# A two-layer mixture kernel on one core: head, gate, second layer's input and last layer's weights in another order, low parts of the down weights on VectorE

## The chip, the core and the metric

The kernel runs on one core of one Trainium2 chip. The metric is the device time of one execution in microseconds, as the median of the runs. PE is TensorE (matmuls), DVE is VectorE, ACT is ScalarE, POOL is GpSimd, SP is SyncE, which here only issues DMAs.

## What is computed

`x` has the shape (2, 1024, 256) in f32: two batches of 1024 tokens. The first layer is a mixture, the second a plain two-matrix layer with a gelu; both are added to their input.

```
# layer 0, for each batch b with its index t
s_i   = relu(x @ share_wi[i]) @ share_wo[i]                    # i = 0, 1, 2
out_a = relu(x @ expert_wi[t])   @ expert_wo[t]
out_b = relu(x @ expert_wi[t+1]) @ expert_wo[t+1]
expert_out = out_a * wa + out_b * wb                           # wa, wb: softmax(gate_vecs / 0.1)
g     = softmax(relu([expert_out[0], s0[0], s1[0], s2[0]] @ gate_w1) @ gate_w2)   # from token 0
x     = x + expert_out*g0 + s0*g1 + s1*g2 + s2*g3
# layer 1, for each batch b with its index e
h     = gelu(x @ fc1_w.T + fc1_b)                              # 256 -> 1024
x     = x + [h @ fc2_w.T + fc2_b, h @ experts_w[e].T + experts_b[e]]   # 192 and 64 columns
```

The width is 256, the hidden width 1024.

## The kernel before

Matmuls run in a rounded 32-bit form (`f32r`). To keep the accuracy, every operand is split into a high part (a copy rounded to `f32r`) and a low part (the operand less its high part), and a product is three matmuls: high by high, high by low, low by high (`product`, L584 to L587). High parts are made by ACT, low parts by DVE and POOL.

The work is cut into 12 **passes** (`PASSES`), each one batch against one weight set: the three shares for both batches, the two experts of either batch, and the last layer for both batches (passes 10 and 11). A pass is four **steps** (`j` 0 to 3), each with 256 of the 1024 hidden units, so there are 48 steps. In a step the two 256 by 256 block matrices of the up projection are multiplied with seven block products instead of eight (P1 to P7), from sums of blocks of the weights (`weight_sums`, POOL) and of x (`X_T1` to `X_T4`). The results are put together by five DVE additions, `U2`, `U3`, `22`, `21` and `12` (`total`, L957). The hidden blocks 11, 22, 21 and 12 then get a high part (ACT, `high`) and a low part (DVE, `low`, L965 or L969), and go through the down projection with eight products (`down`). So a step has 7 + 8 products, 45 matmuls of 512 columns.

The loop over `it` is written out for each engine. In turn `it`, PE alternates the up products of step `it + 1` with the down products of step `it`. In this text "step `it`" is that turn: from the first P1 issued in it to the next one's.

Around this run, at fixed turns: the split of the next weight set, a part for each `j` (`UP_SPLIT`, `DN_SPLIT`; `up_high` and `down_high` on ACT, `up_low` L477 and `down_low` L483 on POOL), the gate of batch 0 (`gate_terms` on DVE, `gate_first` and `gate_second` on PE), the mixture (`MIX`, `MIX_EARLY`, `MIX_LATE`: ACT scales the third share, POOL adds x, made again from its two parts by `x_block`; DVE does three more multiply-adds), the block sums and parts of the new x (`X_SUMS`, `X_SPLIT`), and the transposition of the last layer's weights, which lie the other way in memory (`load_raw` issues 24 small DMAs for each `j`, at turns 33 to 37; `turn_up` and `turn_down` on DVE at turns 35 to 39). Each engine runs its list in order and waits on semaphores.

## Time and profile before

| | us |
|---|---|
| runs: median (lowest to highest, 3 runs) | 568.12 (567.9 to 569.92) |
| the profiled execution, its own time | 567.15 |
| its span | 565.4 |
| PE busy | 523.4 (93%) |
| DVE busy | 363.8 (64%) |
| ACT busy | 256.3 (45%) |
| POOL busy | 242.2 (43%) |

The span runs from the first to the last instruction; the execution's own time is 1.75 us longer. Busy shares are means over the whole span; stretches with different limits are told apart in the rows below. "L585" is line 585 of the kernel before. In a row of the timeline the part in square brackets says how long the engine had been idle and which instruction released it. The matmul rows of one product have three lines, L585, L586 and L587.

### The profile page before, as it was taken

What the parts mean: (1) busy time and instruction counts of PE and PEld (TensorE: products, weight loads), DVE (VectorE), ACT (ScalarE), POOL (GpSimd) and SP (SyncE); (2) the same over time, 40 slices, a digit from 0 to 9 for tenths busy, and PEclk for the clock granted to TensorE, in tenths of its full rate; (3) what the DMA queues carried; (4) which work ended last, traced back from release to release, by engine and by line L of the source; (5) the groups of instructions that cost most, each with busy time, mean ns of one, the idle gap of its engine ahead of it and who ended that gap; (6) DMA issues with size and microseconds to landing.
All of it is one profiled execution on the core that took longest, in us unless ns stands there. A gap on an engine that the chain in (4) does not pass through costs nothing.

```text
span 565.4 us, 6796 instructions
## 1 busy us (share of the span) xinstructions
PE 523.4 (93%) x2240; PEld 423.4 (75%) x2240; DVE 363.8 (64%) x542; ACT 256.3 (45%) x426; POOL 242.2 (43%) x244
## 2 busy tenths in 40 slices
PE   6899999999999999999899999899987786869995
PEld 4678888888888888888688888677865564647874
DVE  3795765656655656566766656777694494878652
ACT  4545334532444444533323435445543546366562
POOL 4758234520036456365220055677697751250100
PEclk8799999999999999999999999999997898889998
DMA  8640101310101412112100022624111520000013
GB/s 241 131 132 20 75 20 37 122 46 0 77 19 38 148 38 73 40 38 75 38 20 37 38 76 74 186 53 110 45 30 27 167 66 11 1 0 0 2 56 94
DMA packets 58296, 35.34 MB, mean 63 GB/s; under 512 B 33172, under 2 KB 53652, under 8 KB 58260
## 3 DMA queue, kind: packets, MB, share of 16 engines
q1 hardware_dynamic: 58260, 34.90, 21.6%
q8 instruction: 18, 0.29, 0.2%
q14 instruction: 18, 0.15, 0.1%
HBM read 26.49 MB, written 8.39 MB: 62 GB/s over the span
## 4 chain that ended last, share of the span: by engine, by line
PE 73%; DVE 10%; POOL 7%; issue 4%; ACT 4%; DMA 1%; SPq 0%; DVEq 0%; ACTq 0%; POOLq 0%
PE out_ps L585 13%; PE out_ps L587 12%; PE out_ps L586 12%; PE up_ps L585 12%; PE up_ps L587 11%; PE up_ps L586 11%; DVE u L957 2%; POOL x_lo L513 2%; POOL back L536 1%; DVE hid_lo L969 1%; DVE mix L1059 1%; DVE mix L1062 1%; DVE c L957 1%; DVE hid_lo L965 1%; DMA mix<-in_x_dram 1%
## 5 line engine op out<-in xcount | busy, mean ns | idle before, releaser
L585 PE MATMUL up_ps<-x_hi,wu_hi 128*128 128x512 f32 x336 | 137.3, 409 | 30.9 <-DVE u L957 25.1
L477 POOL TENSOR_TENSOR wu_lo<-stage_up,wu_hi 128x896 fp32r<-128x896 f32 x31 | 75.2, 2427 | 198.2 <-ACT wu_hi L781 198.2
L585 PE MATMUL out_ps<-hid_hi,wd_hi 128*128 128x512 f32 x384 | 152.1, 396 | 0.0
L587 PE MATMUL out_ps<-hid_hi,wd_lo 128*128 128x512 f32 x384 | 151.6, 395 | 0.0
L586 PE MATMUL out_ps<-hid_lo,wd_hi 128*128 128x512 f32 x384 | 151.3, 394 | 0.0
L957 DVE TENSOR_TENSOR c<-up_ps,u 128x512 f32<-128x512 f32 x144 | 99.3, 690 | 56.5 <-PE up_ps L587 53.6
L586 PE MATMUL up_ps<-x_lo,wu_hi 128*128 128x512 f32 x336 | 133.8, 398 | 0.0
L587 PE MATMUL up_ps<-x_hi,wu_lo 128*128 128x512 f32 x336 | 133.7, 398 | 0.0
L773 ACT ACTIVATE hid_hi<-c 128x512 fp32r<-128x512 f32 x120 | 76.0, 633 | 115.5 <-DVE c L957 113.7
L585 PEld LDWEIGHTS up_ps<-x_hi,wu_hi 128*128 128x128 f32 x336 | 64.7, 192 | 53.3 <-DVE u L957 33.2
L965 DVE SCALAR_TENSOR_TENSOR hid_lo<-c,hid_hi 128x512 fp32r<-128x512 f32 x120 | 94.6, 788 | 0.0
L585 PEld LDWEIGHTS out_ps<-hid_hi,wd_hi 128*128 128x128 f32 x384 | 73.8, 192 | 15.9 <-issue 0.3
L586 PEld LDWEIGHTS out_ps<-hid_lo,wd_hi 128*128 128x128 f32 x384 | 73.6, 192 | 15.7
L587 PEld LDWEIGHTS out_ps<-hid_hi,wd_lo 128*128 128x128 f32 x384 | 73.2, 191 | 15.7
L957 DVE TENSOR_TENSOR u<-up_ps,p_copy 128x512 f32<-128x512 f32 x48 | 33.0, 687 | 66.4 <-PE up_ps L587 61.4
L587 PEld LDWEIGHTS up_ps<-x_hi,wu_lo 128*128 128x128 f32 x336 | 64.9, 193 | 14.1
L586 PEld LDWEIGHTS up_ps<-x_lo,wu_hi 128*128 128x128 f32 x336 | 65.0, 193 | 12.3
L745 ACT COPY p_copy<-up_ps 128x512 f32<-128x512 f32 x48 | 28.2, 587 | 81.0 <-PE up_ps L587 78.8
L483 POOL TENSOR_TENSOR wd_lo<-stage_dn,wd_hi 128x512 fp32r<-128x512 f32 x32 | 42.7, 1335 | 19.4 <-ACT wd_hi L791 19.4
L965 DVE SCALAR_TENSOR_TENSOR hid_lo<-up_ps,hid_hi 128x512 fp32r<-128x512 f32 x40 | 27.6, 690 | 28.2 <-ACT hid_hi L773 28.1
L781 ACT CAST wu_hi<-stage_up 128x896 fp32r<-128x896 f32 x31 | 29.1, 938 | 18.7 <-POOL stage_up L473 18.7
L773 ACT ACTIVATE hid_hi<-up_ps 128x512 fp32r<-128x512 f32 x40 | 23.9, 598 | 29.9 <-PE up_ps L587 29.9
(106 smaller groups left out, 401.5 us busy)
## 6 DMA issues: line engine op xcount, KB each, us to landing
held_share<-spill SPq DMA_DIRECT2D x12, 512.0 KB, 2.7
stage_up<-in_L_cond_expert_wi_dram SPq DMA_DIRECT2D x32, 128.0 KB, 2.6
stage_dn<-in_L_cond_expert_wo_dram SPq DMA_DIRECT2D x16, 256.0 KB, 3.1
...
```

The costliest lines, as they stand in the source:

```text
L477: pool.tensor_tensor(wu_lo[:, j, :, :], stage_up[:, j, 1:8, :], wu_hi[:, j, :, :].bitcast(f32), ALU.subtract).then_inc(wu_ready, 1)
L483: pool.tensor_tensor(wd_lo[:, fs, :], stage_dn[:, fs, :], wd_hi[:, fs, :].bitcast(f32), ALU.subtract).then_inc(wd_ready, 1)
L513: pool.tensor_tensor(x_lo[:, b, op, :], x_whole_of(q, op), x_hi[:, b, op, :].bitcast(f32), ALU.subtract).then_inc(x_ready[q], 1)
L536: pool.tensor_tensor(third, third, whole, ALU.add).then_inc(part_done, 1)
L585: pe.matmul(ps, hi_w, hi_m, start=start, stop=False, skip_group_check=True)
L586: pe.matmul(ps, hi_w, lo_m, start=False, stop=False, skip_group_check=True)
L587: return pe.matmul(ps, lo_w, hi_m, start=False, stop=stop, skip_group_check=True)
L745: act.copy(p1_copy[:, :], up_ps[0][:, :]).then_inc(p1_saved, 1)
L773: act.activation(dst, src, ACT.Relu).then_inc(hi_done, 1)
L781: act.copy(wu_hi[:, j, :, :], stage_up[:, j, 1:8, :]).then_inc(wu_hi_done, 1)
L957: dve.tensor_tensor(out_[:, :], ps[:, :], other[:, :], ALU.add).then_inc(sum_done, 1)
L965: dve.scalar_tensor_tensor(out=hid_lo[:, n, :], in0=src[:, :], scalar=0.0, in1=hi, op0=ALU.max, op1=ALU.subtract).then_inc(hid_ready, 1)
```

## The change

1. **Head.** ACT's queue issues the first weights (`load_first`), and SP's queue the four pieces of x one behind the other. Step 0's up projection is done with eight plain block products (`first`) in place of seven, into four banks, so it needs no sums of blocks; the four sums of x are made later, for step 1. It reads its weights from the slot of `j` = 3.
2. **Last layer's weights.** They are loaded and transposed at turns 8 to 22 (`RAW_AT`, `TURN_AT`, `KEEP_AT`), kept in DRAM, and loaded like any other weight set at turns 34 to 38 and later.
3. **x.** Both batches' x are kept in DRAM at turns 1 and 7 (`keep_x`) and loaded back for the mixture, so POOL no longer makes them again from their parts there.
4. **Gate.** `gate_terms` of most passes move to the end of a turn; batch 1's last terms come from two one-column instructions (`token`) ahead of the evacuation. The relu of the gate moves from DVE to ACT, and the whole gate of batch 0 runs in turn 28, that of batch 1 in turns 39 and 40.
5. **Mixture and second x.** The mixture is at turns 29, 31, 33, 35 for batch 0 and cut into single multiply-adds over turns 40 to 42 for batch 1. The sums and parts of the new x are made one by one over turns 30 to 38 and 41 to 43, shared between DVE and POOL (`LOW_DVE`, `LOW_POOL`). In turn 43, PE's list is `last_operands`.
6. **Low parts.** `down_low` moves from POOL to DVE, to the end of the turn. The low part of hidden block 12 moves from DVE to POOL from turn 41 on (`last_low`). In the last layer block 11's low part stands behind two additions in place of ahead of them.

```diff
+    X_BATCH = [0, 1, 0, 1]
+    X_MADE = [[X_T1, X_T2, X_T3, X_T4], [X_B11, X_B21, X_B22, X_T2, X_T1, X_T3, X_T4],
+              [X_B11, X_B21, X_T1, X_B22, X_T2, X_T3, X_T4], [X_B11, X_T1, X_B22, X_T2, X_T3, X_B21, X_T4]]
+    LOW_DVE = [[X_T1, X_T2, X_T3, X_T4], [X_B11, X_B21, X_B22, X_T2, X_T1], [X_T3, X_T4], [X_T2, X_T3, X_B21]]
+    LOW_POOL = [[], [X_T3, X_T4], [X_B11, X_B21, X_T1, X_B22, X_T2],
+                [X_B11, X_T1, X_B22, X_T4]]
+    X_STEP = [1, J, L1_STEP, L1_STEP + J]
+
+    POOL_LOW = L1_STEP + 1
...
+        RAW_AT = [8, 11, 14, 17, 20]
+        TURN_AT = [10, 13, 16, 19, 21]
+        KEEP_AT = [11, 14, 17, 20, 22]
+
+        MIX = {29: 0, 31: 1, 33: 2, 35: 3}
...
+            def first(blk):
+
+                c, t = BLOCK[blk]
+                ps = [up_ps[0], up_ps[1], up_ps[2], aux_ps][USED.index(blk)]
+                for k in range(DK):
+                    w = 2 * k + c
+                    b, op = [[(0, X_B11), (0, X_B21)], [(1, 0), (0, X_B22)]][t][k]
+                    if blk == "11" and k == 0:
+                        pe.wait_ge(first_w, 1)
+                    if blk == "11":
+                        pe.wait_ge(first_x, k + 1)
+                    if blk == "22":
+                        pe.wait_ge(first_x, 3 + k)
+                    mm = product(ps[:, :], wu_hi[:, J - 1, w, :], wu_lo[:, J - 1, w, :], x_hi[:, b, op, :],
+                                 x_lo[:, b, op, :], k == 0, k == DK - 1)
+                mm.then_inc(up_done, 1)
...
+            def last_operands(it):
+
+                down(it, "11", 0)
+                down(it, "11", 1)
+                up(it + 1, "P1")
+                down(it, "21", 0)
+                down(it, "21", 1)
+                up(it + 1, "P6")
+                down(it, "22", 0)
+                up(it + 1, "P2")
+                down(it, "22", 1)
+                up(it + 1, "P7")
+                up(it + 1, "P5")
+                down(it, "12", 0)
+                up(it + 1, "P4")
+                down(it, "12", 1)
+                up(it + 1, "P3")
...
+                if it == X_STEP[3] - 1:
+                    last_operands(it)
+                    continue
...
+            def last_low(s):
+
+                n = ring(s, "12")
+                pool.wait_ge(hi_done, made_count(s, "12"))
+                pool.tensor_tensor(hid_lo[:, n, :], c12[:, :], hid_hi[:, n, :].bitcast(f32), ALU.subtract)\
+                    .then_inc(hid_pool, 1)
...
+            def load_first():
+                for k in range(DK):
+                    act.dma_start(stage_up[:, 0, 2 * k:2 * k + 2, :],
+                                  share_wi[0][k * P:(k + 1) * P, 0:2 * P].rearrange("p (f c) -> p f c", c=P))\
+                        .then_inc(up_loaded[0], 16)
+                act.dma_start(stage_dn[:, 0:2, :], share_wo[0][0:2 * P, :].rearrange("(f p) d -> p f d", p=P))\
+                    .then_inc(dn_loaded[0], 16)
...
-            def down_low(m, j):
-                fs = slice(2 * j, 2 * j + 2)
-                pool.wait_ge(wd_hi_done, set_count(m, j) + 1)
-                pool.tensor_tensor(wd_lo[:, fs, :], stage_dn[:, fs, :], wd_hi[:, fs, :].bitcast(f32),
-                                   ALU.subtract).then_inc(wd_ready, 1)
...
+            def down_low(m, j):
+                fs = slice(2 * j, 2 * j + 2)
+                dve.wait_ge(wd_hi_done, dn_count(m, j))
+                dve.tensor_tensor(wd_lo[:, fs, :], stage_dn[:, fs, :], wd_hi[:, fs, :].bitcast(f32),
+                                  ALU.subtract).then_inc(wd_ready, 1)
...
+            def token():
+
+                p = GATE_PASSES[1][-1]
+                b = PASSES[p][1]
+                dve.wait_ge(down_done, used_count(J * p + J - 1, "21"))
+                dve.wait_ge(out_taken[0], evacuated(0, p - 1))
+                for k in range(DK):
+                    dve.scalar_tensor_tensor(out=gate_token[:, k:k + 1], in0=out_ps[0][k][:, 0:1],
+                                             scalar=pair_w[:, b, 1:2], in1=mix[:, TB * b, k, 0:1], op0=ALU.mult,
+                                             op1=ALU.add).then_inc(token_done, 1)
...
+                for step in steps:
+                    if step == 0:
+                        dve.wait_ge(gate_step, GATE_STEPS * (b + 1))
+                        dve.wait_ge(held_in[n], 16 * 4)
+                        dve.scalar_tensor_tensor(out=s2, in0=s2, scalar=gate[:, b, 3:4], in1=whole, op0=ALU.mult,
+                                                 op1=ALU.add).then_inc(mix_part, 1)
+                    elif step == 1:
+                        if (b, o) == (1, 0):
+                            dve.wait_ge(mix_part, 2 * n + 1)
+                        else:
+                            dve.wait_ge(part_done, n + 1 - b)
+                        if t == 1:
+                            dve.wait_ge(out_taken[1], evacuated(1, GATE_PASSES[b][-1] if b else 5))
+                        dve.scalar_tensor_tensor(out=at, in0=at, scalar=gate[:, b, 0:1], in1=s2, op0=ALU.mult,
+                                                 op1=ALU.add).then_inc(mix_part, 1)
+                    elif step == 2:
+                        dve.wait_ge(mix_part, 2 * n + 1 + b)
+                        dve.scalar_tensor_tensor(out=at, in0=s0, scalar=gate[:, b, 1:2], in1=at, op0=ALU.mult,
+                                                 op1=ALU.add).then_inc(mix_part, 1)
+                    else:
+                        dve.wait_ge(mix_part, 2 * n + 2 + b)
+                        dve.scalar_tensor_tensor(out=at, in0=s1, scalar=gate[:, b, 2:3], in1=at, op0=ALU.mult,
+                                                 op1=ALU.add).then_inc(mix_step, 1)
...
+                if it < POOL_LOW:
+                    low(it, "12")
...
+                if it in DN_SPLIT:
+                    down_low(*DN_SPLIT[it])
```

The change moves instructions in each engine's list. The names are those of the rows: `up_ps`, `out_ps` are banks, `hid_hi`, `hid_lo` the parts of the hidden blocks, `wd_lo` the low part of the down weights.

DVE at the head. Before, the first addition of step 0 (`u2`) stands behind the last part of x:

```order
L1082 TENSOR_TENSOR back<-x_raw,out_ps00 128x512 [waits raw_kept]
L1082 TENSOR_TENSOR back<-out_ps11,back 128x512 [waits t_made0,x_turned]
L1086 TENSOR_TENSOR x_lo<-back,x_hi 128x512 [waits xhi_done0]
L1082 TENSOR_TENSOR back<-out_ps11,x_raw 128x512
L1086 TENSOR_TENSOR x_lo<-back,x_hi 128x512 [waits xhi_done0]
L1082 TENSOR_TENSOR back<-out_ps01,back 128x512 [waits t_made0]
L1086 TENSOR_TENSOR x_lo<-back,x_hi 128x512 [waits xhi_done0]
L1078 TENSOR_TENSOR x_lo<-out_ps11,x_hi 128x512 [waits xhi_done0]
L1086 TENSOR_TENSOR x_lo<-back,x_hi 128x512 [waits xhi_done0]
L957 TENSOR_TENSOR u2<-up_ps1,p1_copy 128x512 [waits up_done,p1_saved]
```

After, in the same place:

```order
L1283 TENSOR_TENSOR back<-x_raw,out_ps00 128x512 [waits raw_kept]
L1286 TENSOR_TENSOR back<-out_ps11,back 128x512 [waits t_made0]
L1288 TENSOR_TENSOR back<-out_ps11,x_raw 128x512
L1291 TENSOR_TENSOR back<-out_ps01,back 128x512 [waits t_made0]
L1135 SCALAR_TENSOR_TENSOR hid_lo<-up_ps0,hid_hi 128x512 [waits hi_done]
L1301 TENSOR_TENSOR wd_lo<-stage_dn,wd_hi 128x512 [waits wd_hi_done]
L1266 TENSOR_TENSOR x_lo<-back,x_hi 128x512 [waits xhi_done0] x2
L1135 SCALAR_TENSOR_TENSOR hid_lo<-up_ps1,hid_hi 128x512 [waits hi_done]
L1266 TENSOR_TENSOR x_lo<-back,x_hi 128x512 [waits xhi_done0] x2
L1135 SCALAR_TENSOR_TENSOR hid_lo<-up_ps2,hid_hi 128x512 [waits hi_done]
L1125 TENSOR_TENSOR u2<-up_ps1,p1_copy 128x512 [waits up_done,p1_saved]
```

The sums of x stand together, the low parts of step 0's hidden blocks are taken straight from the banks, and the first low part of the down weights and the low parts of the sums stand between them.

DVE at the end of turn 6 and the start of turn 7, in which a weight set is split. Before:

```order
L957 TENSOR_TENSOR c12<-up_ps2,u2 128x512 [waits up_done]
L965 SCALAR_TENSOR_TENSOR hid_lo<-c21,hid_hi 128x512 [waits hi_done]
L957 TENSOR_TENSOR u2<-up_ps1,p1_copy 128x512 [waits sum_done,up_done,p1_saved]
L965 SCALAR_TENSOR_TENSOR hid_lo<-c12,hid_hi 128x512 [waits hi_done]
L965 SCALAR_TENSOR_TENSOR hid_lo<-up_ps0,hid_hi 128x512 [waits hi_done]
L957 TENSOR_TENSOR u3<-up_ps1,u2 128x512 [waits sum_done,up_done]
```

After:

```order
L1125 TENSOR_TENSOR c12<-up_ps2,u2 128x512 [waits up_done]
L1135 SCALAR_TENSOR_TENSOR hid_lo<-c21,hid_hi 128x512 [waits hi_done]
L1301 TENSOR_TENSOR wd_lo<-stage_dn,wd_hi 128x512 [waits wd_hi_done]
L1125 TENSOR_TENSOR u2<-up_ps1,p1_copy 128x512 [waits sum_done,up_done,p1_saved]
L1135 SCALAR_TENSOR_TENSOR hid_lo<-c12,hid_hi 128x512 [waits hi_done]
L1135 SCALAR_TENSOR_TENSOR hid_lo<-up_ps0,hid_hi 128x512 [waits hi_done]
L1125 TENSOR_TENSOR u3<-up_ps1,u2 128x512 [waits sum_done,up_done]
```

One instruction, `wd_lo`, has come in ahead of the next turn's `u2`; there are 32 such in the program, and each has gone from POOL's list.

DVE at the end of turn 39 and the start of turn 40, where batch 1's gate runs. Before:

```order
L957 TENSOR_TENSOR u2<-up_ps1,p1_copy 128x512 [waits sum_done,up_done,p1_saved]
L969 TENSOR_TENSOR hid_lo<-c12,hid_hi 128x512 [waits hi_done]
L1032 TENSOR_SCALAR gate_hid<-zeros,aux_ps 128x128 [waits gate_up]
L1032 TENSOR_SCALAR gate_hid<-zeros,aux_ps 128x128
L969 TENSOR_TENSOR hid_lo<-p1_copy,hid_hi 128x512 [waits hi_done]
L957 TENSOR_TENSOR u3<-up_ps1,u2 128x512 [waits sum_done,up_done]
L957 TENSOR_TENSOR c22<-up_ps2,u3 128x512 [waits sum_done,up_done]
L957 TENSOR_TENSOR c21<-up_ps1,u2 128x512 [waits up_done]
L1038 TENSOR_REDUCE gate_max<-aux_ps 128x1 [waits gate_logits]
L1040 TENSOR_SCALAR gate_bias<-gate_max 128x1 [waits gate_step]
L969 TENSOR_TENSOR hid_lo<-c22,hid_hi 128x512 [waits hi_done]
```

After:

```order
L1139 TENSOR_TENSOR hid_lo<-c21,hid_hi 128x512 [waits hi_done]
L1301 TENSOR_TENSOR wd_lo<-stage_dn,wd_hi 128x512 [waits wd_hi_done]
L1218 TENSOR_REDUCE gate_max<-aux_ps 128x1 [waits gate_logits]
L1220 TENSOR_SCALAR gate_bias<-gate_max 128x1 [waits gate_step]
L1125 TENSOR_TENSOR u2<-up_ps1,p1_copy 128x512 [waits sum_done,up_done,p1_saved]
L1225 TENSOR_REDUCE gate_sum<-gate_exp 128x1 [waits gate_exp_done]
L1227 RECIPROCAL gate_inv<-gate_sum 128x1 [waits gate_step]
L1229 TENSOR_SCALAR gate<-gate_exp,gate_inv 128x4 [waits gate_step]
L1152 SCALAR_TENSOR_TENSOR mix<-out_ps10,pair_w,mix 128x512 [waits out_taken1,down_done]
L1152 SCALAR_TENSOR_TENSOR mix<-out_ps11,pair_w,mix 128x512
L1139 TENSOR_TENSOR hid_lo<-c12,hid_hi 128x512 [waits hi_done]
L1125 TENSOR_TENSOR u3<-up_ps1,u2 128x512 [waits sum_done,up_done]
```

The two wide instructions on `gate_hid` are gone from DVE, the maximum has moved ahead of `u2`, the softmax behind it, and half of the evacuation (`mix<-out_ps10` and `out_ps11`) from ahead of `u2` to behind the softmax.

## Rows read from the trace of the kernel before

**Rows 1.** Stretches A:B, length, busy us (count) of PE, PEld, DVE, ACT, POOL; PEclk, DMA share, GB/s.
```profile
0.00:22.12 22.12, 14.97 (x54) 11.30 (x54) 10.92 (x17) 9.79 (x16) 11.59 (x24) 0.77 0.78 197
22.12:268.00 245.88, 245.44 (x1081) 202.53 (x1080) 155.53 (x240) 109.16 (x184) 111.53 (x113) 1.00 0.20 61
74.20:155.80 81.60, 81.60 (x361) 67.59 (x360) 49.33 (x77) 33.17 (x56) 22.04 (x24) 1.00 0.16 52
268.00:310.94 42.94, 41.09 (x181) 33.71 (x180) 29.26 (x43) 14.84 (x25) 6.67 (x7) 1.00 0.09 31
310.94:407.69 96.75, 93.94 (x414) 76.60 (x413) 66.18 (x103) 44.99 (x75) 54.02 (x50) 1.00 0.31 85
407.69:454.97 47.28, 37.08 (x136) 28.85 (x135) 30.05 (x41) 20.12 (x32) 36.01 (x34) 0.86 0.27 67
454.97:507.50 52.53, 39.12 (x144) 29.27 (x143) 38.70 (x53) 27.63 (x44) 20.07 (x15) 0.87 0.08 20
507.50:551.09 43.59, 43.53 (x197) 35.05 (x198) 29.64 (x46) 26.47 (x46) 2.30 (x3) 1.00 0.06 19
551.09:565.40 14.31, 8.25 (x41) 6.07 (x39) 3.51 (x5) 3.35 (x6) 0.00 (x0) 0.82 0.32 93
```

**Rows 2.** Timeline of even steps, DVE and PE: start us, us, instruction [idle <-releaser].
```profile
127.50 0.69 DVE L957 TENSOR_TENSOR u<-up_ps,p_copy 128x512 f32<-128x512 f32 x1 [2.17 <-PE up_ps L587]
...
129.28 0.39 PE L585 MATMUL up_ps<-x_hi,wu_hi 128*128 128x512 f32 x1
...
130.16 0.69 DVE L957 TENSOR_TENSOR u<-up_ps,u 128x512 f32<-128x512 f32 x1
...
132.00 0.39 PE L585 MATMUL up_ps<-x_hi,wu_hi 128*128 128x512 f32 x1
...
134.85 0.68 DVE L965 SCALAR_TENSOR_TENSOR hid_lo<-c,hid_hi 128x512 fp32r<-128x512 f32 x1
...
145.65 1.00 DVE L1025 SCALAR_TENSOR_TENSOR gate_part<-gw,spill,gate_part 128x256 f32<-128x256 f32 x2
```

**Rows 3.** Timeline of PE in the head.
```profile
7.60 2.29 PE L652 MATMUL out_ps<-ident,mix 128*128 128x128 f32 x8 [2.56 <-DMA mix<-in_x_dram]
...
10.39 0.64 PE L585 MATMUL up_ps<-x_hi,wu_hi 128*128 128x512 f32 x1
```

**Rows 4.** Timeline of PE at the stall of step 38, and of POOL before it.
```profile
431.83 0.79 PE L585 MATMUL up_ps<-x_hi,wu_hi 128*128 128x512 f32 x1 [4.20 <-DVE u L957]
...
422.97 4.24 POOL L513 TENSOR_TENSOR x_lo<-mix,x_hi 128x512 fp32r<-128x512 f32 x3
```

**Rows 5.** Timeline of SP's DMA queue: two issues of x, one raw load.
```profile
0.75 0.97 SPq L288 DMA_DIRECT2D mix<-in_x_dram  x2
...
2.75 0.94 SPq L288 DMA_DIRECT2D mix<-in_x_dram  x2
...
362.32 3.86 SPq L355 DMA_DIRECT2D spill<-in_L_cond_fc_w_dram  x8
```

**Rows 6.** Instructions by line and shape: count, busy us, mean ns, idle before.
```profile
L965 DVE SCALAR_TENSOR_TENSOR hid_lo<-c,hid_hi 128x512 fp32r<-128x512 f32 x120 | 94.6, 788 | 0.0
...
L483 POOL TENSOR_TENSOR wd_lo<-stage_dn,wd_hi 128x512 fp32r<-128x512 f32 x32 | 42.7, 1335 | 19.4 <-ACT wd_hi L791 19.4
...
L1073 DVE TENSOR_TENSOR x_lo<-back,x_hi 128x512 fp32r<-128x512 f32 x4 | 2.6, 678 | 0.0
```

**Rows 7.** Timeline of DVE, then of POOL, in step 32.
```profile
358.27 2.39 DVE L965 SCALAR_TENSOR_TENSOR hid_lo<-c,hid_hi 128x512 fp32r<-128x512 f32 x1
...
358.00 2.11 POOL L477 TENSOR_TENSOR wu_lo<-stage_up,wu_hi 128x896 fp32r<-128x896 f32 x1 [1.05 <-ACT wu_hi L781]
```

**Rows 8.** Timeline of DVE, the gate terms at the start of step 24.
```profile
270.72 2.71 DVE L1025 SCALAR_TENSOR_TENSOR gate_part<-gw,mix,gate_part 128x256 f32<-128x256 f32 x2
```

**Rows 9.** Timeline of ACT, the tables around batch 1's exponential.
```profile
466.85 1.28 ACT L854 ACT_TABLE_LOAD   x1
468.14 0.26 ACT L854 ACTIVATE gate_exp<-aux_ps,gate_bias 128x4 f32<-128x4 f32 x1
```

824 lines of the change are left out of this document (464 added, 360 removed).

## The prediction

> **What bounds the kernel now.** I read the shares of the engines first: PE 93% busy, DVE 64%, POOL 43%. Then the busy time by stretches [rows 1]. The eight steps from 74.20 to 155.80 us take 81.60 us, all of it PE: an even step is 10.20 us, 45 matmuls at 0.227 us each. Nothing in the change touches that number but by making someone late. So I cut the span into the head (22.12 us until turn 0 begins), 47 steps that would take 47 x 10.20 = 479.4 us, and the tail after step 46 (14.31 us). What is over is 565.40 - 22.12 - 479.4 - 14.31 = 49.6 us, and the stretches say where: steps 0 to 23 245.88 - 244.8 = 1.1; steps 24 to 27 42.94 - 40.8 = 2.1; steps 28 to 36 96.75 - 91.8 = 4.95; steps 37 to 39 47.28 - 30.6 = 16.7; steps 40 to 42 52.53 - 30.6 = 21.9; steps 43 to 46 43.59 - 40.8 = 2.8. The granted clock is 1.00 in the even stretches and 0.86 and 0.87 where 38.6 us are lost, 0.77 in the head: long waits also cost clock.
>
> Then the timelines. In an even step [rows 2] `u2` starts at 127.50 and PE's P7, which waits for it, at 129.28: `u2` ends at 128.19, 1.1 us ahead. `u3` ends at 130.85 and P4 starts at 132.00, again 1.1. DVE had been idle 2.17 us before `u2`. So DVE can take 2.17 + 1.1 = 3.3 us more between two steps before PE waits. In the head PE waits for x's second half, 2.56 us, and its first product starts at 10.39 [rows 3]; step 0's 21 matmuls would be done 4.8 us later, at 15.2, and turn 0 starts at 22.12, so 6.9 us go to waits and clock between them. At the stall of step 38 PE waits 4.20 us for `u`; POOL stood in x's low parts (4.24 us for three) with the weights' split queued behind them, and DVE waits for both [rows 4].
>
> **The head.** The second pair of x issues now starts at 2.75 us, behind a pair of weight loads, the first at 0.75 [rows 5]. With the weights on ACT's queue, the second pair starts at about 1.75, 1.0 earlier. If what follows moves with it, the transposes start at 6.6 instead of 7.60 and the first product at 9.4 instead of 10.39 [rows 3]. Step 0's up projection is then 24 matmuls (before 21) with no wait between them: the last hidden banks need only x's parts, which DVE has by then. 24 x 0.227 = 5.4 us, to 14.8. At half clock they would take 10.9, to 20.3. I add 0.9 for a start at half clock: 15.7, against 22.12, a gain of 6.4 (bounds 1.8 and 7.3). DVE's list then holds 11 instructions from the sums to the last low part of the hidden blocks, 11 x 0.68 = 7.5 us at most, before the first `u2`. With x's parts done by about 10.6, they end by 18.1, and P7 of step 1 would come at 15.7 + 6 x 0.68 = 19.8: hidden.
>
> **The low parts of the down weights.** On POOL they are 32 x 1.335 = 42.7 us, on DVE 32 x 0.68 = 21.8 by the nearest row, a subtraction with the same operands' kinds [rows 6]. They stand where DVE waits 2.17 us, so in an even split step they cost nothing: 0.68, and 1.00 for a pair of gate terms where POOL is quiet [rows 2], is under 3.3. In turn 16 two transposes, at about 0.68 each, and gate terms meet them: 3 x 0.68 + 1.0 = 3.0, just under; I allow 0.3. In steps 0 to 2 there is no turn of slack: the low part starts at 135.45 - 135.40 = 0.05 into the next step by [rows 2], ends at 0.73, and the down product that reads it would start at 0.68. That is 0.1 a step, and in step 1 POOL's x sums stand in the way, 1.1 more. With the 1.1 that is there already, steps 0 to 23 get 2.3 over. SP's raw loads (0.48 us an issue, 3.86 for eight [rows 5], so 24 are about 11.6) have three steps for each and the weights are loaded three steps ahead: nothing.
>
> DVE and POOL can stop each other. In step 32 `hid_lo` took 2.39 us in place of 0.68: POOL's `wu_lo` ran from 358.00 to 360.11 and DVE's ended 0.55 later [rows 7]. Over all 120 such instructions the mean is 788 ns [rows 6], 0.11 over, 12.7 us in all, nearly all hidden. The move takes 42.7 us of such POOL work out and puts 21.8 in on DVE, so I count no further loss in even steps; bounds: none, and a whole POOL instruction (2.11) for each of the 28 that are not in the first steps, 59 us. I take the lower end, since POOL has little left: 22.04 us over four split steps is 5.5 a step, without the low part 4.2 of 10.20 [rows 1]. The Trainium skill (SBUF — State Buffer, Who interferes with whom) says that a VectorE instruction with two SBUF inputs and a GpSimd one that reads SBUF exclude each other for a whole instruction; the row agrees, and it speaks against this move, as the new instruction has two such inputs. By that rule alone the third rival below is open.
>
> **Steps 24 to 27.** `gate_terms` stood ahead of `u2` and took 2.71 us [rows 8] behind an evacuation. It goes to the turn's end without POOL work beside it. 2.1 becomes 0.
>
> **Steps 28 to 36.** The gate of batch 0 is one turn now and its matmuls stay: 0.9. The four mixtures are three multiply-adds of 0.79 each (the mean of [rows 6]), 2.4, or 3.1 with the low part: 3.1 of 3.3. With POOL's `wu_lo` ahead of `hid_lo` they come out 0.3 to 0.5 late: 1.5 for four. 2.4 in place of 4.95.
>
> **Steps 37 to 39.** The x sums and parts are spread, two POOL instructions a turn: 4.2 + 2 x 1.3 = 6.8 of 10.20, so the chain of [rows 4] is gone. I leave 1.5 of 16.7: batch 1's gate, and one port wait.
>
> **Steps 40 to 42.** DVE's work: an even step is 49.33 / 8 = 6.2 us [rows 1]. Step 40 adds a low part 0.7, an evacuation 1.4, four multiply-adds 3.2 and the small gate steps, about 1: 12.5. Step 41: five multiply-adds 3.95, a low part 0.7, less one `hid_lo` that POOL has: 10.2. Step 42: four multiply-adds 3.2, three x parts 2.0, less one: 10.8. In all 33.5 against 30.6: 2.9 over, and 2.1 for port waits and clock make 5.0 in place of 21.9. The exponential needs two table loads of 1.28 us around it [rows 9]; they lie behind the gate's maximum, and hidden block 12 and `u3` after them have about that much slack. The bounds are 0 (the 3.3 us of slack take it all) and 21.9. The row shows the exponential 0.01 us behind the load's end. The Trainium skill (ScalarE: Activation LUTs, What ACT_TABLE_LOAD costs) puts a switch at about 2.66 us with a drain; by it two switches would cost 2.8 more here. The trace does not show that in its 1.28.
>
> **Steps 43 to 46.** Turn 43's order waits for x's last block, 0.6, and 0.2 for POOL's `hid_lo`; the rest stays: 3.1 in place of 2.8. The tail stays 14.3.
>
> **The sum.** 15.7 + 479.4 + (2.3 + 0 + 2.4 + 1.5 + 5.0 + 3.1 = 14.3) + 14.3 = 523.7 us of span. The profiled execution's own time is 1.75 over its span (567.15 against 565.40), so 525.5 us. It stood 1.0 under the median of the runs (568.12), so 525.5 may be that much low.
>
> **Rivals.**
> 1. *DVE becomes the bound in the last stretch.* Over turns 39 to 43 it is full, its list is in order, and each wait for ACT's gelu or POOL's third share stops all behind it. If in each of four steps it loses two POOL instructions of 1.3, that is 10.4, with about 1 of clock: 525.5 + 11.4 = 537. For it: DVE work above is 33.5 of 30.6. Against: many instructions were cut so that they need not wait.
> 2. *The waits vanish nearly whole.* Slack takes steps 40 to 42 (-5.0), the mixtures and the start cost nothing (-3.5): 517. For it: 3.3 us of slack at each step. Against: clock after any stall.
> 3. *Slower.* The place is DVE at a turn's end in the 28 split steps: `wd_lo` and three `hid_lo` each wait for a POOL instruction of 1.3. 4 x 1.3 + 0.68 = 5.9, over 3.3 by 2.6, x 28 = 73: 598. It decides from a loss of 42.6 / 28 = 1.5 a step. Against: POOL runs 4.2 of 10.20 us, and the 120 `hid_lo` lose only 0.11 on average now.
> 4. *The head gains nothing*, since x lands when it did and the clock is at half: 20.3 in place of 15.7, 530. For it: PEclk 0.77 there. It is inside the range.
>
> **How the numbers follow.** The forecast has 0.55, with its own range from 519 to 532; rival 1 0.20, rival 2 0.10, rival 3 0.03, rival 4 0.12. The range reaches to rivals 1 and 2: 516 to 538. A measurement of this kernel can tell about 0.5% (2.8 us) from no change. All cases but rival 3 are over 5% faster: faster 0.96, same 0.01, slower 0.03.
>
> **What would show it.** Right: turn 0's first matmul near 15.7; even steps of 10.20 with `wd_lo` at 0.68 in DVE's old gap; no PE wait at steps 24, 37, 38; a granted clock of 1.00 up to step 40; PE waits of 5 us in steps 40 to 42, released by DVE's `u`. Wrong: `wd_lo` far over 0.68, steps of more than 10.3 in the middle (a port cost), stalls in steps 28 to 36 released by a late load back from DRAM, or 10 us and more lost after step 39.

## The result and the profile after

The changed kernel takes 536.43 us (median of 4 runs, 536.29 to 536.59) beside 568.62 of the kernel before on the same chip (567.9 to 569.92): 0.9432 of it, 95% interval 0.9412 to 0.9451, so 5.5 to 5.9% faster. The forecast was 525.5 with a range from 516 to 538. The sign and the range held; the point was 10.9 us too low, and outside the forecast's own narrower range, 519 to 532.

From the page of the changed kernel: busy time by engine, PE and its granted clock in 40 slices of the span, and two of the costliest groups of instructions.

```profile
span 534.6 us, 6856 instructions
...
PE 512.8 (96%) x2243; PEld 417.6 (78%) x2243; DVE 387.2 (72%) x565; ACT 256.2 (48%) x427; POOL 206.2 (39%) x212
...
PE   7998999999999999999999999999799999779996
...
PEclk9999999999999999999999999999799999999999
...
L1125 DVE TENSOR_TENSOR c<-up_ps,u 128x512 f32<-128x512 f32 x141 | 97.3, 690 | 52.7 <-PE up_ps L661 49.1
...
L1135 DVE SCALAR_TENSOR_TENSOR hid_lo<-c,hid_hi 128x512 fp32r<-128x512 f32 x117 | 96.0, 821 | 1.5 <-ACT hid_hi L908 1.5
```

PE went from 93 to 96% of the span and DVE from 64 to 72%; PE's row has one dent at slice 29, where its clock dips too, and one near the end. The same cuts as in [rows 1], now of the changed kernel (microseconds, then busy time and instructions of each engine, granted clock, DMA):

```profile
0.00:16.56 16.56, 13.85 (x57) 11.40 (x57) 8.15 (x13) 9.41 (x16) 7.01 (x16) 1.00 0.86 224
16.56:265.88 249.32, 246.73 (x1082) 202.08 (x1080) 178.40 (x272) 109.58 (x185) 92.82 (x101) 1.00 0.32 89
265.88:306.86 40.98, 40.98 (x182) 33.71 (x180) 29.84 (x46) 14.85 (x25) 4.29 (x5) 1.00 0.12 39
306.86:407.80 100.94, 96.43 (x414) 78.12 (x413) 79.14 (x109) 47.13 (x80) 51.22 (x48) 0.97 0.32 105
407.80:439.09 31.29, 31.29 (x141) 25.71 (x139) 22.75 (x37) 17.92 (x29) 20.02 (x21) 1.00 0.28 93
439.09:476.61 37.52, 31.95 (x141) 25.53 (x139) 35.91 (x48) 25.92 (x42) 17.52 (x12) 1.00 0.09 28
476.61:521.60 44.99, 43.64 (x198) 35.03 (x196) 30.17 (x43) 28.09 (x49) 12.00 (x11) 1.00 0.06 18
521.60:534.60 13.00, 7.98 (x41) 5.97 (x39) 2.82 (x4) 3.34 (x6) 1.29 (x1) 0.97 0.35 102
```

The excess of a step is its length over 10.20 us. Each row's excess stands beside the forecast's; for the head and the tail it is the whole length. Turn 43 of the changed kernel begins with down products (`last_operands`), and the cut stands at the first of them.

| stretch | before | forecast | measured |
|---|---|---|---|
| head | 22.1 | 15.7 | 16.6 |
| steps 0 to 23 | 1.1 | 2.3 | 4.5 |
| steps 24 to 27 | 2.1 | 0 | 0.2 |
| steps 28 to 36 | 4.95 | 2.4 | **9.1** |
| steps 37 to 39 | 16.7 | 1.5 | 0.7 |
| steps 40 to 42 | 21.9 | 5.0 | 6.9 |
| steps 43 to 46 | 2.8 | 3.1 | 4.2 |
| tail | 14.3 | 14.3 | 13.0 |

The gain is where it was expected: 5.6 us in the head, 16.0 in steps 37 to 39 and 15.0 in steps 40 to 42. Which part of the change brings how much within a stretch was not measured: the experiments below are about what the forecast missed, and none takes a whole part back. Most of the miss, 6.7 of 10.9 us, is steps 28 to 36, and 6.50 us of those 9.1 are one step, 34. Its timeline in the changed kernel (start, duration, engine, line, operation; idle time before it and its releaser in brackets; SPq is SP's queue):

```profile
361.42 0.95 DVE L1301 TENSOR_TENSOR wd_lo<-stage_dn,wd_hi 128x512 fp32r<-128x512 f32 x1
362.29 1.28 DVE L1212 SCALAR_TENSOR_TENSOR gate_part<-gw,spill,gate_part 128x256 f32<-128x256 f32 x2
...
362.40 0.38 SPq L307 DMA_DIRECT2D stage_dn<-in_L_cond_expert_wo_dram  x1
...
363.66 0.33 SPq L450 DMA_DIRECT2D spill<-held_share  x1
...
368.91 0.72 ACT L950 ACTIVATE spill<-spill,gate 128x512 f32<-128x512 f32 x1 [3.03 <-DMA spill<-held_share]
...
370.19 1.37 DVE L1135 SCALAR_TENSOR_TENSOR hid_lo<-c,hid_hi 128x512 fp32r<-128x512 f32 x1 [1.53 <-ACT hid_hi L908]
...
375.08 2.21 POOL L540 TENSOR_TENSOR wu_lo<-stage_up,wu_hi 128x896 fp32r<-128x896 f32 x1 [1.05 <-ACT wu_hi L918]
...
375.40 2.45 DVE L1260 SCALAR_TENSOR_TENSOR mix<-spill,gate,mix 128x512 f32<-128x512 f32 x1
377.77 0.68 DVE L1125 TENSOR_TENSOR u<-up_ps,p_copy 128x512 f32<-128x512 f32 x1
...
378.50 0.80 PE L659 MATMUL up_ps<-x_hi,wu_hi 128*128 128x512 f32 x1 [3.78 <-DVE u L1125]
```

Follow it in time. On DVE the gate terms of turn 32 stand behind the new `wd_lo` and end at 363.57. SP, which waits first for `wd_lo` (the load at 362.40) and then for the gate terms, issues the third mixture block's load back at 363.66. ACT stands 3.03 us on it, with the high parts of two hidden blocks behind; DVE stands 1.53 for the first of them. The turn's end then holds a `wd_lo` and three multiply-adds, the last of which takes 2.45 us beside POOL's `wu_lo`, and `u` is ready at 378.45. PE waits 3.78 us for it, and the next five us run at half clock, 0.43 us a matmul in place of 0.23.

So after the first run there were two theories. **Late load**: step 34 comes from the load back and what it holds up. **DVE too full**: it comes from `wd_lo` on DVE, which the mixtures leave no room for. And for steps 40 to 42, whether DVE's own work is over, as forecast, or its waits for GpSimd.

### The profile page after: what moved, and what is told of

It is laid out like the page before. It is cut to its first block, busy times and chain, and to the rows that moved or that the text cites. A ratio compares the mean times of both kernels' runs of the same rounds, so it can differ in the third digit from the quotient of the medians.

```text
span 534.6 us, 6856 instructions
## 1 busy us (share of the span) xinstructions
PE 512.8 (96%) x2243; PEld 417.6 (78%) x2243; DVE 387.2 (72%) x565; ACT 256.2 (48%) x427; POOL 206.2 (39%) x212
## 4 chain that ended last, share of the span: by engine, by line
PE 76%; DVE 9%; issue 3%; ACT 1%; DMA 1%; SPq 0%; DVEq 0%; ACTq 0%
PE out_ps L659 13%; PE out_ps L661 13%; PE out_ps L660 13%; PE up_ps L659 12%; PE up_ps L661 12%; PE up_ps L660 12%; DVE hid_lo L1139 1%; DVE c L1125 1%; DVE wd_lo L1301 1%; DVE hid_lo L1135 1%; DVE mix L1252 1%; DVE u L1125 1%; DVE x_lo L1266 1%; PE aux_ps L784 1%; DMA spill<-held_share 1%
## 5 line engine op out<-in xcount | busy, mean ns | idle before, releaser
L661 PE MATMUL out_ps<-hid_hi,wd_lo 128*128 128x512 f32 x384 | 149.9, 390 | 0.0
L659 PE MATMUL up_ps<-x_hi,wu_hi 128*128 128x512 f32 x335 | 133.1, 397 | 11.8 <-DVE u L1125 10.3
L1125 DVE TENSOR_TENSOR c<-up_ps,u 128x512 f32<-128x512 f32 x141 | 97.3, 690 | 52.7 <-PE up_ps L661 49.1
L660 PE MATMUL up_ps<-x_lo,wu_hi 128*128 128x512 f32 x335 | 131.2, 392 | 0.0
L661 PE MATMUL up_ps<-x_hi,wu_lo 128*128 128x512 f32 x335 | 131.0, 391 | 0.0
L908 ACT ACTIVATE hid_hi<-c 128x512 fp32r<-128x512 f32 x117 | 74.0, 633 | 106.5 <-DVE c L1125 105.1
L1135 DVE SCALAR_TENSOR_TENSOR hid_lo<-c,hid_hi 128x512 fp32r<-128x512 f32 x117 | 96.0, 821 | 1.5 <-ACT hid_hi L908 1.5
L661 PEld LDWEIGHTS up_ps<-x_hi,wu_lo 128*128 128x128 f32 x335 | 63.3, 189 | 13.4
L660 PEld LDWEIGHTS up_ps<-x_lo,wu_hi 128*128 128x128 f32 x335 | 63.4, 189 | 12.4
L1125 DVE TENSOR_TENSOR u<-up_ps,u 128x512 f32<-128x512 f32 x47 | 32.3, 687 | 8.1 <-PE up_ps L661 7.2
```

The source lines that it names most:

```text
L659: pe.matmul(ps, hi_w, hi_m, start=start, stop=False, skip_group_check=True)
L660: pe.matmul(ps, hi_w, lo_m, start=False, stop=False, skip_group_check=True)
L661: return pe.matmul(ps, lo_w, hi_m, start=False, stop=stop, skip_group_check=True)
L908: act.activation(dst, src, ACT.Relu).then_inc(hi_done, 1)
L1125: dve.tensor_tensor(out_[:, :], ps[:, :], other[:, :], ALU.add).then_inc(sum_done, 1)
L1135: dve.scalar_tensor_tensor(out=hid_lo[:, n, :], in0=src[:, :], scalar=0.0, in1=hi, op0=ALU.max, op1=ALU.subtract).then_inc(hid_ready, 1)
```

## Experiments

All were run beside the kernel before, whose median was between 565.7 and 568.6 us, so medians of different groups of runs compare to 1 or 2 us. The 95% intervals of the ratios are 0.3 to 0.9% to either side, so no difference of under 3 us between two variants is clear by the ratios alone; such a difference rests on the excess of single steps, from one profile each. In most steps that repeats within 0.1 us. It does not in step 0, which starts earlier or later (0 to 1.6 us), nor where granted clock is lost behind PE's waits. Step 34 lost 5.4, 5.4, 5.4, 6.1 and 6.5 us in the five profiles with the changed kernel's list there. Steps 2 and 3 lost 1.6 us more in one profile each, with the same waits. In steps 40 to 42 the same list of work lost 6.9 us in three profiles and 9.5 to 10.7 in four others, with waits that differ by under 0.5 us: the rest is clock.

**1. `homes`: the load without its wait.** The buffers of batch 0's third and fourth mixture blocks are exchanged, so the third block's load no longer waits for the gate terms and goes out a turn earlier (the waits inside `load_back` follow; lines left out are marked).

```diff
-        MIX_HOME = [[one, one, two, one],
+        MIX_HOME = [[one, one, one, two],
...
                 if it == 32:
-                    load_back(0, 3)
+                    load_back(0, 2)
                 if it == 33:
-                    load_back(0, 2)
-                if it == 35:
+                    load_back(0, 3)
+                if it == 36:
                     load_back(1, 0)
```

> Only the buffers of batch 0's third and fourth mixture blocks are exchanged: the third goes to the set of buffers that is free after the second block, the fourth to the one that waits for the eighth pass's stores and gate terms; batch 1's first block is loaded one step later, after mixture block 4. Theory 1 (the load back started late, at 363.66 us, behind the gate terms of turn 32, and everything at step 34 follows from it): the third block's issues start at about the end of turn 31's mixture, ACT's multiply at turn 33 finds its operand there, step 34's excess of 6.50 us falls to under 1, and the median falls by 5 to 6.5 us, to 530 to 531.5. Theory 2 (DVE is overfull there with the low part of the down weights, the mixture and a wait for GpSimd): the load comes earlier, but step 34 keeps 3 us or more of excess, and the median falls by less than 3 us. A third way: batch 1's first block is now late, and steps 40 to 42 lose more than their 6.9 us.

Measured: 531.14 us (ratio 0.9384, 0.934 to 0.9427). Step 34's excess fell from 6.50 to 0.60, steps 1 to 33 and 40 to 46 kept theirs within 0.1. In this kernel the load goes out at 353.92, ACT does not wait for it, and the last multiply-add does not meet `wu_lo`:

```profile
353.92 0.47 SPq L450 DMA_DIRECT2D back<-held_share  x1
...
365.78 0.73 ACT L950 ACTIVATE back<-back,gate 128x512 f32<-128x512 f32 x1
...
372.96 0.75 DVE L1260 SCALAR_TENSOR_TENSOR mix<-back,gate,mix 128x512 f32<-128x512 f32 x1
```

Late load is confirmed, with `wd_lo` still on DVE, and the third way is excluded (steps 40 to 42: 6.9 as before).

**2. `low_pool`: the low parts on GpSimd again.**

`low_on_pool` is true for all but `(0, 0)`. The first piece is from GpSimd's list, the second from DVE's; the semaphores follow.

```diff
                     up_low(*UP_SPLIT[it])
+                if it in DN_SPLIT and low_on_pool(*DN_SPLIT[it]):
+                    down_low(*DN_SPLIT[it])
...
-                if it in DN_SPLIT:
+                if it in DN_SPLIT and not low_on_pool(*DN_SPLIT[it]):
                     down_low(*DN_SPLIT[it])
```

> The changed kernel with 31 of the 32 low parts of the down projection's weights on GpSimd again (at its old place, behind the up weights' low part); the first one, ahead of turn 0, stays on DVE. Theory 1 (in even steps DVE's slack hides them, and they cost time only where DVE is full: steps 1 to 3, 34 and 40 to 42): even split steps stay at 10.20 us, steps 40 to 42 lose about 4 us instead of 6.9, and the median is 534 to 538, within 0.5% of 536.4. Theory 2 (GpSimd has no room for 31 x 1.33 us more, now that it has x's parts and the hidden block's low part too): steps 37 to 42 lose over 15 us, and the median is above 545. Theory 3 (the port: each low part on DVE costs a wait for GpSimd): the middle of the kernel is shorter with it on GpSimd, by over 0.1 us a split step.

Measured: 529.93 us (0.9335, 0.9308 to 0.9362), outside all three: beside the late load, the placement on DVE costs 6.5 us by the medians, 5.5 by the ratios. Not by the port in even steps (10.20 in both) and not by steps 40 to 42 (7.9 against 6.9): step 34 is again the place, 0.90 for 6.50. Its timeline in this kernel:

```profile
360.32 0.33 SPq L460 DMA_DIRECT2D spill<-held_share  x1
...
365.69 0.72 ACT L968 ACTIVATE spill<-spill,gate 128x512 f32<-128x512 f32 x1 [1.74 <-DMA spill<-held_share]
...
371.40 0.75 DVE L1278 SCALAR_TENSOR_TENSOR mix<-spill,gate,mix 128x512 f32<-128x512 f32 x1
372.07 0.68 DVE L1143 TENSOR_TENSOR u<-up_ps,p_copy 128x512 f32<-128x512 f32 x1
...
372.81 0.50 PE L677 MATMUL up_ps<-x_hi,wu_hi 128*128 128x512 f32 x1 [0.20 <-DVE u L1143]
```

The load goes out 1.2 us earlier in its turn, since DVE's gate terms have no `wd_lo` ahead of them and SP's wait for `wd_lo` is over; ACT stands 1.74 in place of 3.03; and the turn's end has no `wd_lo` and no multiply-add that meets `wu_lo` (0.75 for 2.45). Together, 1.3 + 0.95 + 1.7, that is a little over the 3.6 us by which PE's wait is shorter; a wait of 0.20 costs no clock. Steps 29 to 36 other than 34 gave 1.7 us with DVE (1.17 in step 32) and 0.1 with GpSimd.

**3. `both`: the two edits.**

> Both edits that helped: the buffers of the third and fourth mixture blocks exchanged, and 31 of the 32 low parts of the down weights on GpSimd. Theory 1 (each removes the same stall of step 34, and beyond it the placement is worth only the 1.15 us of step 32 and some 0.5 us in steps 0 to 3): 528.5 to 530, within 0.3% of the 529.93 of the kernel with the placement alone and 1 to 2.5 us under the 531.14 of the one with the buffers alone. Theory 2 (the two gains are of different kinds and add): about 524.7. A third way: batch 1's first block, loaded a step later, lands late once GpSimd has the low parts too: over 531.5.

Measured: 529.66 us (0.9347, 0.9302 to 0.9392). Theory 1: the stall is the same one, and the two gains do not add. With the load in time the placement is worth little: 1.5 us by medians of two groups of runs, and by the steps 1.4 us won with GpSimd in steps 28 to 36 and 0.2 in steps 1 to 3, with 0.5 lost in step 39.

**4. `third_late`: the load late, ACT not blocked.** In turn 33 `third(0, 2)` stands behind both `high` calls.

> The changed kernel; in turn 33 ACT multiplies the third mixture block's share behind both hidden blocks' high parts instead of ahead of them. The load back stays as late as it is. Theory 1 (what costs is that ACT stands 3.03 us on the load with the hidden blocks' high parts behind it, so DVE, then PE, stand too): the excess of step 34 falls from 6.50 to 1 to 3 us and the median by 3.5 to 5.5 us. Theory 2 (the late block costs the same wherever ACT waits for it, since DVE's multiply-adds of that block stand at the turn's end and DVE works in order): the excess stays at 5 us or more and the median within 1 us of 536.4.

Measured: 533.09 us (0.9392, 0.9349 to 0.9436); step 34's excess 1.15. The load is issued 3.1 us into its turn (3.4 in the changed kernel), and ACT does the hidden blocks while it is under way:

```profile
368.51 0.63 ACT L908 ACTIVATE hid_hi<-c 128x512 fp32r<-128x512 f32 x1 [0.33 <-DVE c L1127]
369.05 0.71 ACT L950 ACTIVATE spill<-spill,gate 128x512 f32<-128x512 f32 x1
...
375.38 0.50 PE L659 MATMUL up_ps<-x_hi,wu_hi 128*128 128x512 f32 x1 [0.85 <-DVE u L1127]
```

So what costs is what stands behind the wait on ACT. The median fell only 3.3 us, a little under what was expected, though step 34 gave 5.3: steps 40 to 42 lost 10.7 in this profile, most of it clock behind a wait of 3.11 us that was 3.07 in the changed kernel.

**5. `gate_ahead`: gate terms ahead of `wd_lo`.**

> The changed kernel with the gate terms ahead of the low part of the down weights at a turn's end on DVE, not behind it. The load back that waits for the gate terms of turn 32 is issued 0.7 to 1.0 us earlier, at about 362.8 us of that span. Theory 1 (step 34 loses what the load is late by, us for us, plus clock after a long stall): its excess falls by 1 to 2.5 us, and the median by as much. Theory 2 (the load is not what decides): no change, 536.4 within 0.5. Theory 3 (a threshold: with GpSimd's low part the load came 3.3 us earlier and the stall was nearly gone, 0.90): already this 1 us takes 4 us or more away.

Measured: 537.26 us (0.947, 0.943 to 0.951), step 34's excess 7.73. It does not decide between the theories, since the edit failed in its aim: the gate terms met POOL's `x_lo` and took 2.12 us for 1.28, `wd_lo` behind them ended later, and SP, which waits for both, issued at 363.43, 3.55 us into the turn in place of 3.42. ACT then stood longer for the data than in the changed kernel:

```profile
359.92 2.12 DVE L1212 SCALAR_TENSOR_TENSOR gate_part<-gw,spill,gate_part 128x256 f32<-128x256 f32 x2
...
369.67 0.72 ACT L950 ACTIVATE spill<-spill,gate 128x512 f32<-128x512 f32 x1 [3.91 <-DMA spill<-held_share]
```

**6. `pool_small`: GpSimd's work in turns 40 to 42 left out.**

> The changed kernel with GpSimd's instructions of turns 40, 41 and 42 cut to 8 columns each: they still wait and signal as before, but their work is left out, so the output is not the reference's. It prices GpSimd's share in the 6.9 us of steps 40 to 42. Theory 1 (DVE's own work there, some 28.5 us at undisturbed durations, fits into 30.6, and what is over is the port: 7.5 us of waits of its two-input instructions for GpSimd's): the excess of steps 40 to 42 falls to 1.5 us or less, step 43's too, and the median falls by 5.5 to 8 us. Theory 2 (as I forecast, 2.9 us of DVE work over and the rest port and clock): 2.9 to 4 us stay and the median falls by 3 to 4 us.

Measured: 529.2 us (0.9325, 0.9281 to 0.9370). Steps 40 to 42 in this kernel, same columns as above:

```profile
439.65:471.25 31.60, 31.48 (x141) 25.71 (x139) 29.03 (x50) 25.92 (x42) 3.90 (x12) 1.00 0.11 34
```

31.60 in place of 37.52: the excess is 1.0. DVE's work is 29.03 us in place of 35.91 for nearly the same instructions, so about 6.9 us of its "busy" time was waiting for GpSimd. Theory 1 holds; my 2.9 us of DVE work over does not exist. One multiply-add there, in the changed kernel and then without GpSimd's work:

```profile
453.13 1.77 DVE L1252 SCALAR_TENSOR_TENSOR mix<-mix,gate,spill 128x512 f32<-128x512 f32 x1
```

```profile
451.80 0.75 DVE L1261 SCALAR_TENSOR_TENSOR mix<-mix,gate,spill 128x512 f32<-128x512 f32 x1
```

**7. `pool_busy`: GpSimd full in two quiet steps.**

> The changed kernel with eight additions of 128x512 on GpSimd in each of turns 11 and 12, on a spare buffer that nobody reads, so that GpSimd is busy through two steps in which it did nothing. It measures the mechanism of my third rival at a place of its own. Theory 1 (only DVE's instructions with two inputs in SBUF wait for GpSimd's, each up to one instruction; the ones that read PSUM do not): hid_lo from c takes 1.2 to 1.9 us in place of 0.68, u and c stay at 0.68, DVE has 2 to 3.5 us less slack a step, and PE loses under 0.5 us a step. Theory 2 (all of DVE is slowed): u and c lengthen too, and the two steps take 12 us or more each in place of 10.20.

Measured: 539.67 us (median of 2; 0.9516, 0.9436 to 0.9596). POOL's 16 additions, then DVE, in this kernel:

```profile
132.41 24.36 POOL L632 TENSOR_TENSOR spare<-spare 128x512 f32<-128x512 f32 x16 [23.31 <-DVE c L1136]
...
135.71 1.67 DVE L1146 SCALAR_TENSOR_TENSOR hid_lo<-c,hid_hi 128x512 fp32r<-128x512 f32 x1
137.30 0.68 DVE L1146 SCALAR_TENSOR_TENSOR hid_lo<-up_ps,hid_hi 128x512 fp32r<-128x512 f32 x1
...
152.42 0.68 DVE L1136 TENSOR_TENSOR c<-up_ps,u 128x512 f32<-128x512 f32 x1
...
154.12 2.95 DVE L1223 SCALAR_TENSOR_TENSOR gate_part<-gw,spill,gate_part 128x256 f32<-128x256 f32 x2
```

`hid_lo` from `c` (two inputs in SBUF) waits; the same instruction from `up_ps` beside it does not, nor does `u` or `c`. The steps of turns 11 and 12 stay at 10.20, and PE loses 2.2 us only in step 13, after the gate terms had taken 2.95 and GpSimd's own weights came late. The first of these waits is 1.67 us, the others 0.74 to 1.20, so theory 1 holds, with less than it expected of most. In a step without new weights even a full GpSimd costs PE nothing. Rival 3 of the forecast was about steps that split weights; there the answer is the changed kernel itself, whose even split steps stayed at 10.20 us with its own, smaller load on GpSimd. The Trainium skill (SBUF — State Buffer, Who interferes with whom) says that a VectorE instruction with at most one SBUF input, outside the two-port performance modes, does not contend with GpSimd; these rows agree, and the mean of `c` over 141 instructions is 690 ns in the changed kernel and 690 here.

**8. `low_pool_first`: only the first set on GpSimd.**

> The changed kernel with only the first set's three later low parts of the down weights (turns 0 to 2) on GpSimd. Theory 1 (DVE's list is full in turns 1 and 2, where the low part stood 1.77 us behind GpSimd and PE waited for it 1.03 and 0.51 us): steps 0 to 3 lose 1.5 to 2.5 us in place of 4.4, so the median falls by 2 to 3 us. Theory 2 (GpSimd is in x's sums and parts there for 3.5 and 2.6 us at a time, so its own low part comes even later): steps 1 to 3 lose 5 us or more, and the median rises by 1 to 4 us.

Measured: 537.62 us (0.9465, 0.9435 to 0.9495), with 5.35 us lost in steps 1 to 3. These are theory 2's numbers, but not its reason: PE waits for no low part of the weights, but 1.97 us for `u`, behind x's low parts, and step 2 loses 3.87. In `low_pool`, the same program up to there, the wait was 1.98 and the step lost 2.29; so 1.6 us is clock. Without that, the placement in steps 1 to 3 is worth 0.2 us, for GpSimd (3.8 against 4.0).

**9. `head_sp`: all first loads on SP's queue.**

> The first weights' three loads go to SP's queue behind x's four, instead of to ACT's queue beside them. Theory 1 (the two queues side by side slowed x: 62 to 74 GB/s in the first slices, where the kernel before had 92 to 388): x lands earlier, the first transposes start by 4.5 us in place of 4.96 and the last at 7.8 in place of 8.43, and the first product starts at 9.9 or earlier if the weights, issued from 2.7 us on, are there by then. Theory 2 (the rate at the start is the same whatever the queues, and x lands as before): the transposes stay within 0.2 us, and the weights land about 2 us later, so the first product starts at 11.5 to 12.5 and the median rises by 1 to 2 us.

Measured: 537.33 us (0.9461, 0.9429 to 0.9493). PE's first transpositions and first product, in the changed kernel and then in this one:

```profile
4.96 0.66 PE L771 MATMUL out_ps<-ident,mix 128*128 128x128 f32 x2 [1.03 <-DMA mix<-in_x_dram]
...
8.43 1.54 PE L771 MATMUL out_ps<-ident,mix 128*128 128x128 f32 x6 [0.32 <-DMA mix<-in_x_dram]
...
10.48 0.77 PE L659 MATMUL up_ps<-x_hi,wu_hi 128*128 128x512 f32 x1
11.05 0.63 PE L660 MATMUL up_ps<-x_lo,wu_hi 128*128 128x512 f32 x1
11.48 0.46 PE L661 MATMUL up_ps<-x_hi,wu_lo 128*128 128x512 f32 x1
11.77 0.39 PE L659 MATMUL up_ps<-x_hi,wu_hi 128*128 128x512 f32 x1
```

```profile
3.79 2.13 PE L771 MATMUL out_ps<-ident,mix 128*128 128x128 f32 x8
...
7.32 1.54 PE L771 MATMUL out_ps<-ident,mix 128*128 128x128 f32 x6 [0.45 <-DMA mix<-in_x_dram]
...
9.84 0.79 PE L659 MATMUL up_ps<-x_hi,wu_hi 128*128 128x512 f32 x1
```

Both halves of x come 1.1 us earlier when the weights are not loaded beside them: that part of theory 1 holds, and in the twelve profiles with the changed kernel's loads the first transposition never starts before 4.85. Its first product is inside the spread of those twelve (9.78 to 10.67). Then ACT waits 2.75 us for the weights, and step 0 has 1.59 us of excess in place of 0.38, so step 0 ends later than in the changed kernel (27.52 against 27.14 us). The two effects nearly cancel, and the medians do not tell the kernels apart.

**10 and 11. `x_later`, `dve_last`: each on top of `both`.** The first splits `x_lows(1, X_B11, X_B21, X_B22)` and puts the last of the three in turn 3. The second is

```diff
-    POOL_LOW = L1_STEP + 1
+    POOL_LOW = NS
...
-                    mixture(1, 1, 1, 2)
+                    mixture(1, 1, 0, 1, 2)
```

with the same step 0 for blocks 2 and 3. The `third` on ACT and the GpSimd `mixture` of all three blocks are taken out.

> The kernel with both edits (529.66 us), and one of batch 1's x low parts on DVE moved from the end of turn 1 to the middle of turn 3, so that two instead of three stand ahead of turn 2's u, where they took 4.91 us behind GpSimd's sums and weights. Theory 1 (each instruction there waits for one of GpSimd, so one less brings u forward by what it took): step 2's excess of 2.28 falls to under 1.2 and the median by 1 to 1.6 us, or by less where the moved one delays turn 3. Theory 2 (DVE waits there for GpSimd's instruction to end in any case): step 2 stays at 2 us or more, no change.

> The kernel with both edits (529.66 us), and in the last stretch work taken off GpSimd and ACT and given to DVE: the hidden block 12's low part from step 41 on (GpSimd had it, 1.3 to 1.7 us each), and batch 1's last three mixture blocks get their third share and the rest in one multiply-add on DVE (0.73 each), in place of ACT's multiply and GpSimd's add. Theory 1 (a GpSimd instruction that meets DVE's two-input ones costs DVE about what DVE would need to do the work itself): the excess of steps 40 to 43 stays at 8 to 10 us and the median within 1.5 us of 529.7. Theory 2 (DVE is the bound by its own list, so 7 x 0.68 + 3 x 0.73 = 7 us more work make it later): over 532. Theory 3 (the waits for GpSimd and ACT are what is left there): 526 to 528.

Measured: 527.69 us (0.9302, 0.9240 to 0.9363) and 527.95 us (0.9302, 0.9241 to 0.9364). Steps 2 and 3 together lost 1.24 in place of 3.01, so theory 1 of the first (its median fell 2.0 us, a little more than expected). Steps 40 to 42 lost 4.34 in place of 7.19, which is theory 3 of the second and refutes the other two: with 7 us more work given to DVE, about half of it in steps 40 to 42, its busy time there went from 33.72 to 33.04 us. The rows are of `both` and of `dve_last`, columns as above:

```profile
432.14:469.93 37.79, 34.41 (x141) 27.60 (x139) 33.72 (x45) 25.92 (x42) 19.64 (x14) 0.91 0.09 28
```

```profile
431.35:466.30 34.95, 32.32 (x142) 25.53 (x142) 33.04 (x50) 23.44 (x37) 12.09 (x10) 1.00 0.10 31
```

GpSimd's three additions and its `hid_lo` no longer stop it, and for these three blocks it waits for no third share. The two have different clocks there (0.91 and 1.00); against profiles without lost clock the gain is 2.6 us (6.9 to 4.3).

**12. `best`: all four edits.**

> All four edits together: buffers exchanged, the low parts of the down weights on GpSimd, one of x's low parts moved to turn 3, and the last stretch's hidden block 12 and mixture shares on DVE. Theory 1 (they act in different steps: 2.1 us in steps 0 to 3, 2.9 in steps 40 to 42, so they add): 525 to 527 us. Theory 2 (the time that a step saves is lost at the next stall, where DVE is full): no faster than the 527.7 and 527.95 of the two with three edits.

Measured: 525.61 us (median of 5; 0.9253, 0.9226 to 0.9281), theory 1. Its median is the lowest of all, 2.1 us under the next; its granted clock is at 9 tenths or more in all 40 slices.

## Why the prediction was right, and where it failed

*Right.* Even steps stayed at 10.20 us with `wd_lo` in DVE's slack, though it took 0.68 us only in 19 of 32 places, 0.85 to 0.95 in nine and 1.77 in four: 28.5 us in all in place of 21.8. The chain of [rows 4] is gone: no PE wait in steps 37 and 38. The gate's move cleared step 24. The table loads, 1.28 us each as in [rows 9], cost no visible time, and step 40 lost 0.52. The forecast of the gain by stretch (17 us in 40 to 42, 15 in 37 to 39) came to 15.0 and 16.0. The overall range held at its upper end because it had been stretched to rival 1, whose reason is not what happened (below): that part is luck.

*Failed: steps 28 to 36 (2.4, measured 9.1).* I summed DVE's work at the turn's end, 3.1 of 3.3, and added 0.3 to 0.5 a mixture for the port. With `gate_terms` and `wd_lo` both at the turn's end I asked what that does to DVE, not who waits for them: SP, ahead of a load back. I wrote of SP's list only that its raw loads fit and that the weights are loaded early. Experiments 1 and 4 show the load and the ACT wait as the cause, each worth 5 to 6 us alone; experiment 2 shows that the same stall also goes when `wd_lo` is out of the way. The list of things that would prove me wrong had this case, "a late load back from DRAM"; the sum did not. Of the other signs, 11.1 us were lost after step 39 (6.9 and 4.2), over the 10 that I had named.

*Right size, wrong cause: steps 40 to 42 (5.0, measured 6.9).* PE waited 5.6 us there, released by DVE's `u`, as forecast, but I had 2.9 for DVE's own work over the steps and 2.1 for port and clock. Experiment 6 gives 29.03 us of work for 31.60: nothing over. All but 1.0 us is GpSimd. My count of 33.5 was too high for two reasons. It had three parts of x (2.0 us) in step 42, which run in step 43. And it added whole durations: instructions that follow each other on DVE overlap by up to 0.1 us (in the rows of experiment 7, 135.71 + 1.67 is 137.38, and the next starts at 137.30). The even step that it began from, 6.2 us, is nine instructions of 0.68 to 0.69, with no wait in it.

*Rival 1, DVE as the bound in the last stretch.* Its time, 537, is the one measured, but not for its reason: it put 11.4 us on top of the some 7 that the forecast had in steps 39 to 43, and these lost 9.5 in all. Most of the missing time is in step 34. Its mechanism, two-input instructions stopped by GpSimd's, is what experiments 6 and 11 show.

*Mis-sized: the head (15.7, measured 16.6) and the steps behind it (2.3, measured 4.5).* x hardly landed earlier with its issues, since the weights now travel beside it (experiment 9). The first product came at 10.48, not 9.4; its three matmuls were 0.57, 0.43 and 0.29 us apart and the rest 0.23, so the slow start cost 0.6 in place of the 0.9 that I had put in. What I took for independent, the head's end and step 0, is one thing: in eleven of the twelve profiles with the changed kernel's loads the head ends between 15.3 and 16.9, yet the head plus step 0's excess is 16.5 to 16.9. Where the head ended early PE then waited for a `hid_lo`: DVE's list sets the end of step 0. I had that list hidden: I counted 11 instructions before `u2` where front and trace have 12, took 0.68 for each where two pairs of x's parts took 1.81 and 1.64 us, and asked only about P7, while PE stood for a `hid_lo` that P6, ahead of it, waits for. In steps 1 to 3 I allowed 1.4 for `wd_lo`; it and x's parts, most of them behind GpSimd, made 4.0. The sum for steps 0 to 23 does not come out either: its terms, 0.3, three times 0.1, 1.1 and 1.1, make 2.8 and not 2.3.

*Small ones.* Steps 37 to 39 and the tail came 0.8 and 1.3 below; the span ended 2.7 us after the last copy, not 3.8. Steps 43 to 46 came 1.1 above, 1.9 of their 4.2 in step 43; the cause was not looked for.
